# The expert bias of a mixture layer, moved from TensorE to GpSimd

## What was changed

In `pass_b`, TensorE's transposes of the weights (`turn_cw`) and its bias product (`expert_bias`), ScalarE's copy between them (`keep_cwt`) and VectorE's addition of the product to x5 (`sum_bias`) are removed. GpSimd multiplies each expert's bias row, held in all partitions as part of the weights of the second pass, by the tokens' weights into a new tile `eb` and adds it to `resx`: 16 operations a step, the first ten after its squares of the first half, the other six after those of the second half. The 0.5 MB of bias rows come in a DMA of their own. `finish` keeps the product on TensorE. Cut to its core:

```diff
-    ("qg", 1), ("kg", 1), ("ro1", D), ("ryo", D),
+    ("qg", 1), ("kg", 1), ("ro1", D), ("ryo", D), ("rbe", E8 * D),
...
+        eb = sb("eb", [P, TILES, D])
...
-            sp.dma_start(wts[:, WIDE:BN], weights_b[:, WIDE:BN]).then_inc(loaded.sem, 16)
+            sp.dma_start(wts[:, WIDE:BN - E8 * D], weights_b[:, WIDE:BN - E8 * D]).then_inc(loaded.sem, 16)
+            sp.dma_start(wts[:, BN - E8 * D:BN], weights_b[:, BN - E8 * D:BN]).then_inc(loaded_late.sem, 16)
...
                 def turn_x3():
                     pe.wait_ge(x3_ready.sem, x3_ready.at(n, 1))
-                    bank_free(be_kept, f)
+                    bank_free(gap_ready, f)
                     turn(pe_, x3, x3_turned)
...
-                def turn_cw():
-                    pe.wait_ge(cw_ready.sem, cw_ready.at(f, 1))
-                    bank_free(x3_summed, n)
-                    for t in range(TILES):
-                        last = pe.transpose(pe_[0:E8, t * P:(t + 1) * P], cw[:, t, :], ident)
-                    last.then_inc(cw_turned.sem, 1)
-
-                def expert_bias():
-                    pe.wait_ge(cwt_ready.sem, cwt_ready.at(f, 1))
-                    for t in range(TILES):
-                        last = pe.matmul(pe_[:, t * P:(t + 1) * P], cwt[:, t * P:(t + 1) * P], be_sb[:, :],
-                                         start=True, stop=True)
-                    last.then_inc(be_made.sem, 1)
...
                     values_y(0)
-                if f is not None:
-                    turn_cw()
-                if m is not None:
                     turn_sums(0)
                     scores_y(0)
-                if f is not None:
-                    expert_bias()
-                if m is not None:
                     values_y(1)
...
-                def keep_cwt():
-                    act.wait_ge(cw_turned.sem, cw_turned.at(f, 1))
-                    act.activation(cwt, pe_[0:E8, :], ACT.Copy).then_inc(cwt_ready.sem, 1)
...
+                def expert_bias(some):
+
+                    if some[0] == 0:
+                        pool.wait_ge(cw_ready.sem, cw_ready.at(f, 1))
+                    if f == 0:
+                        pool.wait_ge(loaded_late.sem, 32)
+                    for e in some:
+                        bias = tiled(w("rbe", D * e, D * e + D), TILES)
+                        own(pool.tensor_tensor(eb[:, :, :], bias, over(cw[:, :, e], D), ALU.mult))
+                        before = x5 if e == 0 else resx
+                        last = pool.tensor_tensor(resx[:, :, :], eb[:, :, :], before[:, :, :], ALU.add)
+                        if e < E8 - 1:
+                            own(last)
+                    if some[-1] == E8 - 1:
+                        last.then_inc(be_kept.sem, 1)
...
                     square(0, 6)
+                if f is not None:
+                    expert_bias(range(0, 5))
+                if m is not None:
                     square(1, 0)
                     square(1, 2)
                     square(1, 4)
...
                     square(1, 6)
+                if f is not None:
+                    expert_bias(range(5, E8))
                 if n is not None:
                     place_latents()
...
-                def sum_bias():
-                    dve.wait_ge(be_made.sem, be_made.at(f, 1))
-                    dve.tensor_tensor(flat(resx), pe_[:, :], flat(x5), ALU.add).then_inc(be_kept.sem, 1)
```

More of the change, by code:

```diff
@@ L1146, in finish @@
                 experts(2)
-                pe.wait_ge(cwt_ready.sem, cwt_ready.at(f, 1))
+                pe.wait_ge(cwt_ready.sem, cwt_ready.at(0, 1))
                 for t in range(TILES):
@@ L1483, in pass_b @@
                     root_n(x3_stat, x3_rstd)
-                if f is not None:
-                    keep_cwt()
                 if m is not None:
@@ L1582, in finish @@
                 act.activation(p2, p2, ACT.Exp).then_inc(gap_exp.sem, 1)
-                act.wait_ge(cw_turned.sem, cw_turned.at(f, 1))
+                act.wait_ge(cw_turned.sem, cw_turned.at(0, 1))
                 act.activation(cwt, pe_[0:E8, :], ACT.Copy).then_inc(cwt_ready.sem, 1)
@@ L2242, in pass_b @@
                     scale_s(0)
-                if f is not None:
-                    sum_bias()
                 if n is not None:
@@ L2368, in finish @@
                 mix(0)
-                dve.wait_ge(be_made.sem, be_made.at(f, 1))
+                dve.wait_ge(be_made.sem, be_made.at(0, 1))
                 own(dve.tensor_tensor(flat(resx), pe_[:, :], flat(x5), ALU.add))
@@ L2449 @@
         "rxo": rows(a["L0_xattn_bo"]), "rfg": rows(a["L0_ffn_ln_gamma"]), "rfb": rows(a["L0_ffn_ln_beta"]),
-        "ro1": rows(a["L1_attn_b_o"]), "ryo": rows(a["L1_xattn_bout"]),
+        "ro1": rows(a["L1_attn_b_o"]), "ryo": rows(a["L1_xattn_bout"]), "rbe": rows(a["L1_ffn_be"]),
     }
```

## The program it belongs to

```python
# x5: the tokens after the block before, 128 channels each
logits = x5 @ Wg.T                              # 8 experts
top-2 of logits, softmax over the two -> cw     # 8 weights a token, six are zero
y = sum_e cw[e] * (x5 @ We[e].T + be[e])
x6 = layernorm(x5 + y)
```

## The kernel as it stood

| | |
|---|---|
| median of 3 runs | 2563.65 us (2563.24 to 2567.26) |
| the profiled execution | 2564.7 us, its span 2562.9 us |
| TensorE matmul busy | 2427.5 us, 95% of the span |
| VectorE busy | 1834.5 us, 72% |
| ScalarE busy | 1348.5 us, 53% |
| GpSimd busy | 561.6 us, 22%, 504 instructions |
| chain that ended last | TensorE 77%, VectorE 19%, ScalarE 3% |
| granted TensorE clock, mean | 0.981 |

### Profiler output for the unedited kernel

The page is one execution under the profiler, slowest core; times in us unless marked ns, Lnnn a source line. Parts: engine busy times, 40 slices in busy tenths (PEclk is TensorE's granted clock), DMA queues, the critical chain, the costliest instruction groups (busy, mean ns, idle before and its releaser), DMA issues.

```text
span 2562.9 us, 74534 instructions
## 1 busy us (share of the span) xinstructions
PE 2427.5 (95%) x32626; PEld 1574.8 (61%) x32626; DVE 1834.5 (72%) x4237; ACT 1348.5 (53%) x2355; POOL 561.6 (22%) x504
## 2 busy tenths in 40 slices
PE   7999999999999995899999999999999999999997
PEld 4666666666666663566666666566566566566654
DVE  4787787888888875556766676676676676676655
ACT  3555555555555552455555555555555555555552
POOL 1232322232322233121121121112112112112010
PEclk9999999999999996899999999999999999999998
DMA  2000000000000001000000000000000000000000
GB/s 77 10 11 10 14 10 10 10 10 10 10 10 10 10 7 51 9 2 2 10 10 7 4 10 10 1 10 10 2 10 10 2 10 10 2 10 10 2 5 10
DMA packets 29268, 28.25 MB, mean 11 GB/s; under 512 B 1288, under 2 KB 26128, under 8 KB 28560
## 3 DMA queue, kind: packets, MB, share of 16 engines
q1 hardware_dynamic: 28944, 23.47, 3.0%
HBM read 19.27 MB, written 4.19 MB: 9 GB/s over the span
## 4 chain that ended last, share of the span: by engine, by line
PE 77%; DVE 19%; ACT 3%; issue 1%; POOL 0%; DMA 0%; SPq 0%; POOLq 0%; DVEq 0%; ACTq 0%
PE pa L878 9%; PE pb L913 5%; PE pc L898 5%; PE pa L932 5%; PE pe L973 4%; PE pc L849 4%; PE pd L499 3%; PE pa L432 3%; PE pd L861 2%; PE pd L924 2%; PE pc L436 2%; PE pc L829 2%; PE pb L525 2%; PE pa L450 2%; PE pb L849 2%; PE pc L471 2%
## 5 line engine op out<-in xcount | busy, mean ns | idle before, releaser
L1725 POOL TENSOR_TENSOR sq<-kt 128x512 f32<-128x512 f32 x128 | 136.2, 1064 | 732.0 <-ACT kt L1413 596.7
L878 PE MATMUL pa<-wts,vblk 128*128 128x512 f32 x512 | 250.6, 612 | 0.0
L1630 POOL TENSOR_TENSOR va<-va,small 128x1024 f32<-128x1024 f32 x64 | 121.7, 1902 | 573.4 <-DVE small L1815 573.4
L1434 ACT ACTIVATE st<-st,small 128x1024 f32<-128x1024 f32 x128 | 146.8, 1147 | 137.4 <-DVE st L2128 135.8
L2183 DVE SCALAR_TENSOR_TENSOR y<-pe,small,y 128x128 f32<-128x128 f32 x420 | 147.2, 351 | 72.5 <-PE pe L973 58.0
L2128 DVE TENSOR_TENSOR st<-pc,small 128x1024 f32<-128x1024 f32 x128 | 156.2, 1220 | 44.9 <-PE pc L898 21.3
L1428 ACT ACTIVATE va<-pa 128x1024 f32<-128x1024 f32 x128 | 129.4, 1011 | 63.6 <-PE pa L878 63.4
L898 PEld LDWEIGHTS pc<-qt,kt 64*64 64x64 f32 x8192 | 131.1, 135 | 50.9 <-DVE st L2128 25.2
L1795 DVE TENSOR_SCALAR kt<-pc,wts 128x512 f32<-128x512 f32 x128 | 93.6, 739 | 88.9 <-PE pc L436 88.8
L913 PE MATMUL pb<-va,st 128*64 128x65 f32 x4096 | 149.7, 225 | 0.8 <-ACT va L1428 0.7
L898 PE MATMUL pc<-qt,kt 64*64 64x64 f32 x8192 | 148.7, 221 | 0.7 <-DVE st L2128 0.7
(11 more groups left out here) (358 smaller groups left out, 5199.9 us busy)
## 6 DMA issues: line engine op xcount, KB each, us to landing
x_in<-x SPq DMA_DIRECT2D x16, 256.0 KB, 2.8
c_in<-ctx_t SPq DMA_DIRECT2D x16, 256.0 KB, 2.7
c_in<-ctx SPq DMA_DIRECT2D x16, 256.0 KB, 3.5
out<-zx SPq DMA_DIRECT2D x15, 256.0 KB, 2.5
wts<-weights_b SPq DMA_DIRECT2D x1, 2048.0 KB
wts<-weights_a SPq DMA_DIRECT2D x1, 1032.0 KB, 7.3
wts<-weights_a SPq DMA_DIRECT2D x1, 1024.0 KB, 9.2
wts<-weights_a SPq DMA_DIRECT2D x1, 961.0 KB
```

Source lines behind the costliest of these rows:

```text
L878: last = pe.matmul(pa[:, 512 * h:512 * h + 512], kvt[:, b, :], w("yv", 512 * h, 512 * h + 512), start=True, stop=True)
```

## Timing with the edit

Run time went up by 1.0%.

The changed kernel takes 2590.6 us (median, 2589.02 to 2592.31), against 2563.44 us of the kernel before beside it: a ratio of 1.0103, with a 95% interval of 1.0085 to 1.012. The forecast was 2542.5 us. The profiled execution took 2589.02 us, its span is 2587.2 us.

The account below looks back on a forecast made before the run. The prediction took TensorE to bound the kernel where the change acts: 2563.65 us less 22.8 for the removed groups plus 1.6 allowed back gives 2542.5 us, between 2537 and 2554 us.

Parts of the forecast that it names:

- The gain: TensorE's chain, second pass: removing weight turning (0.44 us) and bias product (1.08 us) saves 1.52 us a step, 22.8 us.
- GpSimd's own time: On GpSimd, 16 operations a step at 1.4 us: ten take 14 of 29 us, six 8.4 of about 20.
- I expect little contention: VectorE beside GpSimd: the copy of the queries took 0.75 us both ways; 1 to 2 us allowed back in all.
- The strongest way to end slower: GpSimd slows some 14 us of VectorE's work by 20%, 2.8 us a step: about 2583 us; chance of slower 0.05.

## Looking back

### Why the prediction was wrong

**The main cause.** GpSimd's new operations (TENSOR_TENSOR, 128x512, within SBUF, the on-chip memory) run back to back while VectorE makes x3, the tokens behind the feed-forward block (four normalising operations of 128x128 from SBUF to SBUF). VectorE then gets about one of them done for each of these operations of GpSimd, so the four take 4.04 us instead of 1.12, and TensorE waits behind VectorE. With the very same work on GpSimd, only started after these operations, they took 1.12 us again and the kernel 2544.1 us instead of 2590.6. With the new work on GpSimd added to the kernel before, nothing removed, the four took 4.05 us and the kernel 2609.0 us.

**The gain was right.** The forecast took the turning of the weights and the bias product, 0.44 + 1.08 = 1.52 us a step, off TensorE's chain, 22.8 us in 15 steps. With only the removals made, and no bias on GpSimd, the kernel took 2543.0 us against 2565.5 beside it: 22.5 us. A step fell from 93.54 to 92.02 us, by 1.52 us. In the traces 14 steps together fell from 1309.9 to 1288.8 us, by 21.1 us; the fifteenth, in which no new group begins, and the tail behind it shortened by 0.3 us only. So the count was one step too high, by less than the spread of the runs.

**GpSimd's own time was right too.** The forecast gave 1.4 us for each of its 16 operations and saw room for them in its idle stretches. A pair took 1.05 + 1.27 us with short gaps, the ten ended at 1547.07, and the square they could have delayed started at 1565.02.

**The step that failed: "I expect little contention".** It rested on one pair of rows: VectorE's copy of the queries took 0.75 us beside a running square and 0.75 us alone. That copy reads PSUM, the memory that matmuls write. The operations that the new work would meet had to be looked at instead, and the normalisation of x3 reads and writes SBUF. The kernel before already showed what that means, once in every step in which it makes x5, in its timeline:

```profile
1512.32 1.27 POOL L1704 TENSOR_TENSOR xbx<-kq,wts 128x512 f32<-128x512 f32 x1
...
1512.65 2.53 DVE L2051 TENSOR_SCALAR x_in<-resx,small 128x128 f32<-128x128 f32 x4 [0.60 <-ACT small L1363]
...
1513.54 1.04 POOL L1725 TENSOR_TENSOR sq<-kt 128x512 f32<-128x512 f32 x1
...
1533.84 1.12 DVE L2051 TENSOR_SCALAR x<-res,small 128x128 f32<-128x128 f32 x4 [0.60 <-ACT small L1363]
```

The same four operations, for x5 instead of x3, took 2.53 us there, beside one addition and one square of GpSimd; for x3, where GpSimd slept, they took 1.12 us. The line group had it as well: a mean of 687 ns for x5 against 342 for x3. Read against GpSimd's plan, that row warns of the change: 1.41 us more beside two of GpSimd's operations.

The Trainium skill states the rule in "SBUF — State Buffer", section "SBUF: two separate sides": VectorE and GpSimd share a pair of ports, which is "an **exclusive lock**, not a bandwidth split", taken by a VectorE operation in a mode that uses both ports or with two SBUF inputs (the latter only against a GpSimd operation that reads SBUF), and the other side waits for a whole instruction. The traces agree in four places: beside GpSimd's TENSOR_TENSOR the fast form and the form with two SBUF inputs were both stretched to about 4 us, and the statistics (one input from SBUF) and the copy from PSUM, 0.87 and 0.75 us, were not. The Trainium skill's page "VectorE: DVE Perf Modes", section "Mode 2×_2P — use both read ports for one tensor", says that a one-input fp32 operation within SBUF runs in that mode at double rate; in the kernel before a 128x512 TENSOR_SCALAR took 0.74 us from PSUM and 0.43 us within SBUF.

One place does not agree, and there the measurement decides. In the kernel before VectorE makes x6 with four operations of this very form and size while GpSimd runs its own TENSOR_SCALAR operations of 128x128, within SBUF too:

```profile
1497.40 3.22 POOL L1660 TENSOR_SCALAR nrm<-state,fstat 128x128 f32<-128x128 f32 x4
1499.53 1.17 DVE L2051 TENSOR_SCALAR zx<-resx,small 128x128 f32<-128x128 f32 x4
```

They took 1.17 us, hardly more than alone; GpSimd's fourth took 0.89 us where its others take 0.79. In one step with only the removals made, the last of the four fell beside GpSimd's next operation, a TENSOR_TENSOR, and was held:

```profile
1584.44 1.29 POOL L1639 TENSOR_TENSOR nrm<-nrm,wts_ab 128x512 f32<-128x512 f32 x1
1584.52 1.30 DVE L2043 TENSOR_SCALAR zx<-resx,small 128x128 f32<-128x128 f32 x1
```

So the form of GpSimd's operation counts as well, not only that of VectorE's. Whether its second input or its size decides, no run here shows.

**The strongest way to end slower had the right engine and the wrong shape.** The prediction priced it as 20% on some 14 us of VectorE's work and gave slower a chance of 0.05. It was 2.9 us on one group of 1.12 us and nothing measurable on the others; an average over the engine hid that this group stands ahead of TensorE's next scores. That its 2.8 us a step comes close to the 2.78 us measured is luck.

**The sum, by steps.** Without contention a steady step takes 92.02 us, with it 94.80: 2.78 us in each of 14 steps, 38.9 us. In six of the 14 the granted clock also fell after the wait (in one of them it read 0.51 for 2.7 us), which made the step 1.56 us longer, 9.4 us in all. Together 48.3 us; the full change took 47.6 us longer than the removals alone (2590.6 - 2543.0). Less the 21.1 us that the removals gave in these steps this is 27.2 us, and 27.2 us were measured.

The kernel that took 2544.1 us delayed GpSimd's work past two normalisations, that of x3 and that of the context (1.10 us), so it does not say what a wait for x3 alone would have given. Why the clock falls in some steps and not in their neighbours, whose wait is as long, stays open.

### What to carry to other kernels

Before work is moved to GpSimd, list the VectorE operations that will run beside it and look at their operands. Beside GpSimd's TENSOR_TENSOR operations of 128x512, those within SBUF that run at the fast rate or take two SBUF inputs got through about one per GpSimd operation here, while the copies from PSUM and the batch statistics went on undisturbed. Look at GpSimd's operations too: beside its TENSOR_SCALAR of 128x128 the same fast form was hardly held up. If a VectorE operation that would be held stands ahead of the engine that sets the time, give GpSimd a wait on its result: here that turned a loss of 27 us into a gain of 21 us, with no work changed. And compare an operation's mean over the places where it stands; the same form at 342 and at 687 ns in one trace is a contention that is already there.

### What the runs showed of the hardware that was not expected

- GpSimd's new operations gave nothing away: they kept 1.05 and 1.27 us, and VectorE's 128x128 operations, 0.34 us in the rows when alone, had a median of 1.2 us and a maximum of 1.43 us. The other way round, GpSimd's square that began 0.36 us into a VectorE operation with two SBUF inputs (stx, 0.69 us) took 1.23 us in place of 1.04.
- The same fast VectorE form was held for 1.30 us beside a GpSimd TENSOR_TENSOR and ran at 0.34 us (median) beside GpSimd's TENSOR_SCALAR of 128x128.
- A SCALAR_TENSOR_TENSOR with both tensors in SBUF was held up as much as the fast TENSOR_SCALAR (4.10 and 4.04 us for four).
- In one step of the changed kernel TensorE worked 3.64 of 6.10 us and the granted clock then read 0.51 for 2.7 us; in the next step it worked 3.64 of 6.13 us and the clock stayed at 1.00. Six of the 14 steps lost 1.56 us in this way, eight did not.
